# Tile 14's second layer and top network held back by twelve slots, its top network in a pair-sum bank

## What was changed

For tile 14 (HELD) alone, every piece of layer 2 and of the top network, on TensorE and on ACT, gets its slot twelve later: layer 2 in slots 382 to 390, top1 in 392 and 393, top2 in 395 and 396, top3 in 398. Its top network writes to zps[0] in place of mps. The first piece of tile 15's layer 2 waits for the copy of tile 14's r2, no longer for the copy of its y.

```diff
+HELD = TILES - 2
+HOLD = 12
...
+        def network(s, lag):
+            t, due = since(s, lag, STEP)
+            if due and t != HELD:
+                return t, True
+            t, due = since(s, lag + HOLD, STEP)
+            return t, due and t == HELD
+
+        def top_bank(t):
+            return zps[0] if t == HELD else mps
...
             def layer2(t, n):
                 if n == 0:
                     pe.wait_ge(g_copied, GROUPS * (t + 1))
-                    wait(pe, y_copied, t)
+                    if t - 1 == HELD:
+                        pe.wait_ge(r2_copied, t)
+                    else:
+                        wait(pe, y_copied, t)
...
-                    pe.matmul(mps[:, cols], wt1[:, 0, cols], gt[t % 2][:, FIELDS, :], start=True, stop=False)
+                    pe.matmul(top_bank(t)[:, cols], wt1[:, 0, cols], gt[t % 2][:, FIELDS, :], start=True, stop=False)
...
                 for n in range(L2_SLOTS):
-                    t, due = since(s, L2_FROM + n, STEP)
+                    t, due = network(s, L2_FROM + n)
                     if due:
                         layer2(t, n)
```

More of the change, by code:

```diff
@@ L372, in top1 @@
                     cols = slice(k * P, (k + 1) * P)
-                    pe.matmul(mps[:, cols], wt1[:, 0, cols], gt[t % 2][:, FIELDS, :], start=True, stop=False)
-                    pe.matmul(mps[:, cols], wt1[:, 1, cols], r2[:], start=False, stop=False)
-                    last = pe.matmul(mps[:, cols], wt1c[:, cols], dense[:, t * P:(t + 1) * P], start=False, stop=True)
+                    pe.matmul(top_bank(t)[:, cols], wt1[:, 0, cols], gt[t % 2][:, FIELDS, :], start=True, stop=False)
+                    pe.matmul(top_bank(t)[:, cols], wt1[:, 1, cols], r2[:], start=False, stop=False)
+                    last = pe.matmul(top_bank(t)[:, cols], wt1c[:, cols], dense[:, t * P:(t + 1) * P], start=False, stop=True)
                 if n == 1:
@@ L383, in top2 @@
                 for c in range(H1 // P):
-                    last = pe.matmul(mps[:, cols], wt2[:, c, cols], h1[:, c, :], start=(c == 0),
+                    last = pe.matmul(top_bank(t)[:, cols], wt2[:, c, cols], h1[:, c, :], start=(c == 0),
                                      stop=(c == H1 // P - 1))
@@ L391, in top3 @@
                 for c in range(H2 // P):
-                    last = pe.matmul(mps[0:1, 0:P], wt3[:, c, :], h2[:, c, :], start=(c == 0), stop=(c == H2 // P - 1))
+                    last = pe.matmul(top_bank(t)[0:1, 0:P], wt3[:, c, :], h2[:, c, :], start=(c == 0), stop=(c == H2 // P - 1))
                 last.then_inc(y_summed, 1)
@@ L423, in _ @@
                 for n in range(2):
-                    t, due = since(s, TOP1 + n, STEP)
+                    t, due = network(s, TOP1 + n)
                     if due:
                         top1(t, n)
-                    t, due = since(s, TOP2 + n, STEP)
+                    t, due = network(s, TOP2 + n)
                     if due:
                         top2(t, n)
-                t, due = since(s, TOP3, STEP)
+                t, due = network(s, TOP3)
                 if due:
@@ L474, in _ @@
             for s in range(SLOTS):
-                t, due = since(s, R2, STEP)
+                t, due = network(s, R2)
                 if due:
@@ L478, in _ @@
                     act.copy(r2[:], mps[:, 0:P]).then_inc(r2_copied, 1)
-                t, due = since(s, H1_AT, STEP)
+                t, due = network(s, H1_AT)
                 if due:
                     act.wait_ge(h1_summed, t + 1)
-                    act.activation(h1[:].rearrange("p a b -> p (a b)"), mps[:], ACT.Relu).then_inc(h1_made, 1)
-                t, due = since(s, H2_AT, STEP)
+                    act.activation(h1[:].rearrange("p a b -> p (a b)"), top_bank(t)[:], ACT.Relu).then_inc(h1_made, 1)
+                t, due = network(s, H2_AT)
                 if due:
@@ L486, in _ @@
                     for a in range(H2 // P):
-                        act.activation(h2[:, a, :], mps[:, a * P:(a + 1) * P], ACT.Relu,
+                        act.activation(h2[:, a, :], top_bank(t)[:, a * P:(a + 1) * P], ACT.Relu,
                                        bias=b2_sb[:, a:a + 1]).then_inc(h2_made, 1)
-                t, due = since(s, Y_AT, STEP)
+                t, due = network(s, Y_AT)
                 if due:
@@ L492, in _ @@
                     wait(act, y_out[t % 2], 16 * (t // 2))
-                    act.copy(y_tile[t % 2][:], mps[0:1, 0:P]).then_inc(y_copied, 1)
+                    act.copy(y_tile[t % 2][:], top_bank(t)[0:1, 0:P]).then_inc(y_copied, 1)
                 i, due = since(s, HIGH, FILLS)
```

## The computation

```python
e = stack([tbl_f[ids[:, f]] for f in range(39)], axis=1)      # 2048 x 39 x 16
X0 = Xi = e
for W in (W0, W1):                                            # 1521x128, 4992x128
    z = einsum('bmd,bnd->bdmn', X0, Xi).reshape(B, 16, 39 * mi)
    Xi = einsum('bdp,po->bod', z, W)                          # B x 128 x 16
    res.append(Xi)
z = concatenate(res, axis=1).sum(-1)                          # B x 256
h = concatenate([z, dense_ctx], axis=1)                       # B x 272
h = maximum(h @ W_top1 + b_top1, 0.0)                         # B x 512
h = maximum(h @ W_top2 + b_top2, 0.0)                         # B x 256
y = h @ W_top3                                                # B x 1
```

## The kernel as it stood

| what | before |
|---|---|
| times, three runs (us) | 853.16, 851.17, 853.92; median 853.16 |
| profiled execution (us) | 852.04 |
| its span (us) | 850.2 |
| TensorE matmul busy (us, share of the span) | 801.4, 94% |
| VectorE (DVE) busy | 560.9, 66% |
| ScalarE (ACT) busy | 533.9, 63% |
| GpSimd (POOL) busy | 523.3, 62% |
| chain that ended last | PE 83%, POOL 12%, issue 4% |

### One profiled run, no edit

The page is one execution under the profiler, slowest core; times in us unless marked ns, Lnnn a source line. Parts: engine busy times, 40 slices in busy tenths (PEclk is TensorE's granted clock), DMA queues, the critical chain, the costliest instruction groups (busy, mean ns, idle before and its releaser), DMA issues.

```text
span 850.2 us, 13645 instructions
## 1 busy us (share of the span) xinstructions
PE 801.4 (94%) x4960; PEld 706.5 (83%) x4960; DVE 560.9 (66%) x946; ACT 533.9 (63%) x1033; POOL 523.3 (62%) x550
## 2 busy tenths in 40 slices
PE   4737798999999999999999999999999999999997
PEld 3526587889898989899898989899898989898887
DVE  4986685576766666676757666675767666666641
ACT  3765675575757576675757576665757575765640
POOL 6777777777777777777777777777576670000000
PEclk9976999999999999999999999999999999999999
DMA  6403112121121212121121212121211211010000
GB/s 158 140 7 84 53 23 69 23 69 24 23 56 26 65 23 70 23 69 23 29 58 25 58 23 70 23 69 24 67 22 25 55 25 60 16 62 17 17 1 1
DMA packets 64073, 37.66 MB, mean 44 GB/s; under 512 B 48681, under 2 KB 60235, under 8 KB 63958
## 3 DMA queue, kind: packets, MB, share of 16 engines
q1 hardware_dynamic: 46598, 32.30, 13.6%
q0 software_dynamic: 17408, 4.49, 6.7%
HBM read 21.00 MB, written 15.74 MB: 43 GB/s over the span
## 4 chain that ended last, share of the span: by engine, by line
PE 83%; POOL 12%; issue 4%; ACT 0%; DVE 0%; DMA 0%; POOLq 0%
PE mps L364 16%; POOL emb L269 11%; PE zps L323 10%; PE x1ps L335 10%; PE x1ps L336 10%; PE x1ps L337 9%; PE gps L355 4%; PE gps L357 4%; PE gps L356 4%; PE mps L384 3%; PE x1ps L342 3%; PE zps L314 3%; PE mps L373 2%; PE mps L374 2%; PE x1ps L332 2%
## 5 line engine op out<-in xcount | busy, mean ns | idle before, releaser
L269 POOL DMA_INDIRECT emb<-tbl_dram,ids_all x544 | 522.6, 961 | 179.2 <-issue 164.6
L454 ACT ACTIVATE zh<-zps 128x512 fp32r<-128x512 f32 x384 | 228.5, 595 | 145.1 <-PE zps L323 144.1
L601 DVE TENSOR_TENSOR zl<-zps,zh 128x512 fp32r<-128x512 f32 x384 | 263.2, 685 | 58.7 <-ACT zps L455 58.2
L455 ACT ACTIVATE zps<-zps 128x512 f32<-128x512 f32 x384 | 228.3, 595 | 0.0
L620 DVE COPY gt<-gps 128x320 f32<-128x320 f32 x256 | 124.9, 488 | 137.4 <-PE gps L357 136.4
L323 PE MATMUL zps<-x2t,sel 80*128 80x512 f32 x384 | 172.0, 449 | 2.2 <-DVE x2t L595 1.1
L364 PE MATMUL mps<-gt,w_sb 128*128 128x128 f32 x1248 | 161.2, 275 | 0.6 <-DVE gt L620 0.6
L364 PEld LDWEIGHTS mps<-gt,w_sb 128*128 128x128 f32 x1248 | 156.6, 191 | 4.8 <-DVE gt L620 0.8
L335 PE MATMUL x1ps<-zh,w0h 128*128 128x512 f32 x384 | 153.5, 400 | 0.0
L336 PE MATMUL x1ps<-zh,w0l 128*128 128x512 f32 x384 | 152.9, 398 | 0.0
L337 PE MATMUL x1ps<-zl,w0h 128*128 128x512 f32 x384 | 151.2, 394 | 0.0
(11 more groups left out here) (74 smaller groups left out, 760.2 us busy)
## 6 DMA issues: line engine op xcount, KB each, us to landing
xrows<-x SPq DMA_DIRECT2D x16, 960.0 KB
xdiag<-xrows SPq DMA_DIRECT2D x256, 40.0 KB
emb<-tbl_dram,ids_all POOLq DMA_INDIRECT x544
wt<-w_top_dram SPq DMA_DIRECT2D x2, 512.0 KB
gt<-w_first_dram SPq DMA_DIRECT2D x1, 384.0 KB, 5.1
gt<-dense_t_dram SPq DMA_DIRECT2D x3, 128.0 KB
gt<-w_second_dram SPq DMA_DIRECT2D x1, 320.0 KB
gt<-tbl_dram SPq DMA_DIRECT2D x5, 62.5 KB
```

The lines of the kernel that those rows point to most:

```text
L269: pool.indirect_dma_start(emb[u][:, f, :], None, tables[f], bass.IndirectOffsetOnAxis(ap=ids_all[:, t, f:f + 1], axis=0)).then_inc(emb_in[ ...
L454: act.activation(zh[:, s % ZRING, :], src, ACT.Square).then_inc(zh_made, 1)
L455: act.activation(src, src, ACT.Square).then_inc(zf_made, 1)
L601: dve.tensor_tensor(zl[:, s % ZRING, :], src, zh[:, s % ZRING, :], ALU.subtract).then_inc(zl_made, 1)
```

## Expected

TensorE was taken to bound the kernel's end. From an average of 852.6 us (median 853.2), 2.8 us of filled idle time less 0.5 given back, net 2.3, left 850.3 to 850.9; predicted 850.6 us, range 849.0 to 852.2.

## Timing with the edit

New time over old: 0.9947, so faster.

| what | before | after |
|---|---|---|
| times (us) | 852.40 median (850.63 to 853.92, 6 runs) | 847.57 median (847.31 to 847.73, 6 runs) |
| ratio after to before | | 0.9947, 95% interval 0.9936 to 0.9959 |
| profiled execution (us), its span | 852.04, 850.2 | 847.73, 845.9 |
| TensorE matmul busy (us, share) | 801.4, 94% | 800.1, 95% |

The changed kernel was run twice more later. The second of these sets, 8 executions, gave a median of 848.66 us (846.97 to 849.47) against 851.74 us of the kernel before on the same chip: ratio 0.9964, interval 0.9952 to 0.9975. Either way the kernel is faster, by 3 to 5 us between medians.

What follows compares the result with a forecast made beforehand.

Steps and rivals of the forecast that it cites:

- Idle time of 2.8 us: Tail, 827.97 to 832.56 us: of 4.59 us, four groups of sums need 1.8, so 2.8 us are idle and fillable.
- Given back, 0.5 us: Loss allowed: 0.3 us for twelve fill slots without work that covered latencies, 0.2 us for waits inside the interleaved network.
- The strongest rival, 853.9 us: Nineteen bare slots fall to the ACT-DVE pace: 3 us lost against 2.8 won, 0.5 us new waits; slower given 0.05.
- the holes' filling: In the tail, 13 layer-2 steps (3 us) before the last sums, more between them, top1 before tile 15's layer 2.
- The time it started from: Whole kernel before: three times and the profiled execution average 852.6 us, median 853.2; the gain is subtracted from these.

## Afterwards

### Why the prediction was wrong

The prediction was 850.6 us, from 849.0 to 852.2; measured were 847.57 us, then 847.49 and 848.66 us in further runs.

The main cause of the gain is the one it gave. In the kernel before, TensorE stood idle in the way out of the last tile: 1.59 us while ACT and DVE split the last quarter's x1, and 0.50 and 0.94 us of copies to gt between and behind the last sums. The change puts tile 14's layer 2 and top1 into these holes: after it TensorE has no wait there, and 26 passes of layer 2, 2.90 us, stand in the first hole. From the same instruction in the third quarter from the end to the end of the span it took 60.3 to 60.4 us in four traces with the old order of the tail (two of them with idle matmuls put in) and 57.4 us in four with the new one: 2.9 us. That is 0.34% of the time and most of the 4.8 us between the first medians. The mechanism was right; what failed are sizes: an allowance that was not needed, and a range that left out how executions of one program differ.

**Idle time of 2.8 us.** The prediction took the 4.59 us between the end of tile 14's work and the start of tile 15's layer 2, less four groups of sums. Right: 2.9 us were won. Counting from start to start was the right way; the busy windows from 825 to 835 us show only 1.59 + 0.73 = 2.3 us idle, because the first pass after a wait counts as busy for longer than the 0.15 us of the others, by 0.24 and 0.26 us in these lines of the chain of the kernel before:

```profile
829.56 0.39 PE gps L355
...
830.83 0.41 PE gps L355
```

**Given back, 0.5 us: the step of the sum that was mis-sized.** It came to nothing. The prediction feared that twelve more slots without layer 2 would show the pace of ACT and DVE, and waits within the interleaved network. But TensorE was 5.00 of 5.00 us busy in every window from 780 to 835 us, with ACT at up to 4.73, and ACT's two long steps of tile 14's top network each had 1.8 us of layer 2 beside them on TensorE (its copy of r2 had the last sums). The profile before had shown such slots full; the allowance stood against its own evidence. It made 2.3 of what was 2.9 us, 0.6 of the 3.0 us by which 847.57 lies under 850.6.

**The strongest rival, 853.9 us.** It feared that nineteen slots in a row without layer 2 and top network fall to the pace of ACT and DVE. It did not occur: TensorE had no wait in these slots and went through them at 1.33 us a slot.

**Both parts.** The prediction gave the holes' filling to layer 2 and top1 together and put no price on the bank of its own that tile 14's top network gets. With only the top network held back, the kernel took 851.14 us against 852.01 for the kernel before, the 1.5 us hole came back, and in its profiled execution the clock was at half for about 3.4 us behind it. With both held back but the top network in the old bank, it took 850.18 us, since TensorE then stood still for its three ACT steps, 1.8 us together: the old bank costs 2.2 us of the tail.

**The time it started from, and the range: the step that put the result outside.** The prediction averaged four executions of before, 852.6 us, which lay 2.75 us apart (851.17 to 853.92), and gave a range of 1.6 us to either side as if that spread were noise about one value. It isn't. TensorE waits from near 137 us for the gathered rows of tile 2, and in some executions its granted clock then falls from 2.4 to 1.2 GHz for 3.4 us. In the profiled execution before it did, from 140.0 to 143.4 us; in the profiled one after it did not, although both programs are the same until after 789 us. From the start of the work that had waited to the same weight load behind it it took 14.46 us before and 13.02 us after, so the half clock cost 1.4 us. The kernel before showed full clock there in another execution, of 849.96 us, with 13.01 us for this stretch. Eight idle matmuls in that wait kept the clock up in the traces and brought the kernel before to 850.65 us (against 852.01, with an interval that just touches no change) and the changed kernel to 847.12 us.

The traces tie this to the whole times. An execution's time less the moment at which the work on tile 2's rows begins is 708.18 to 708.22 us in four traces of the changed kernel, with and without idle matmuls. With the old order of the tail it is 711.05 and 711.11 us in two traces at full clock, and 712.41 and 712.56 us in two with the half clock near 140 us. So three things account for the differences between these executions to within 0.2 us: the tail, 2.9 us; the clock near 140 us, 1.3 to 1.5 us; and the moment at which tile 2's rows let TensorE go on, 138.85 to 140.35 us.

So of the 4.8 us between the medians of six executions 2.9 are the tail, and some 1.9 (1.4 in the profiled pair) go with which executions happened to be drawn. The 3.0 us between 850.6 and 847.57 are then 0.6 from the allowance, 0.5 from the time it started from (850.6 + 2.3 = 852.9, where the median of six is 852.4), and 1.9 that stand in no term of the prediction. The first six of the changed kernel all lay between 847.31 and 847.73 us; eight later ones had a median of 848.66 us, 3.1 us under the kernel before on the same chip, against 2.9 from the traces.

The Trainium skill, in "TensorE: Matmul & The Clock Gate", section "What's actually happening", says that the gate lowers the clock of an idle array and that it watches in windows which run freely, without regard to the kernel's start. The traces agree with the first as far as each fall near 140 us and in the tail came behind 1.50 to 2.52 us of idle TensorE. They fit the second without proving it: the same wait of the same program ended with either clock, and 1.95 us of idle time led to half clock in one trace where 2.06 us did not in another.

What stays open: over all executions the changed kernel averages 848.0 us (18) and the kernel before 851.7 us (70, in five sets), 3.7 us apart. The 0.8 us beyond the tail may be an uneven draw of half clock and of when the gathered rows land (0.8 us later in one profiled execution of the changed kernel than in the first); that isn't shown, and no trace of the changed kernel had the half clock near 140 us. A half clock in the old tail doesn't explain it as far as is known: filling the holes of the old tail with idle work gave nothing (852.03 us against 851.62). Why the clock fell behind the 1.5 us hole when only the top network was held back, and not behind the 1.59 us hole of the kernel before, is open too.

### What to carry to other kernels

Where a software pipeline drains, look for work of the tile before that has no deadline and hold it back until the drain; it needs its own accumulation bank, or its own waits will stand where the holes were. Size the gain from start to start between two instructions that both kernels have, and don't deduct for slots that the profile shows to be full already. Compare such stretches in the traces before crediting a change with the difference of two medians: here 1.4 of the 4.3 us between the two profiled executions arose 640 us ahead of the first moved instruction. And compare where the two traces stand behind a shared wait: the kernel after came to the wait for tile 2's rows 0.8 us later, waited 0.7 us less and lost nothing by it.

### What the runs showed of the hardware

- The two kernels, the same program up to there, keep step to 0.01 us from 154 us to 789 us, and differ by 2.1 us in how they passed a single wait near 137 us: 0.7 us are a longer wait (2.52 against 1.82 us) and 1.44 us the half clock behind it.
- Half clock came after waits that had not looked costly: after 2.52 us and 1.95 us of idle TensorE near 140 us, and after 1.50 us with a second, shorter wait in the tail. It lasted about 3.4 us each of these times. Near 140 us it cost 1.3 and 1.4 us; in the tail it cost 1.6 us beside the 1.5 us of the hole itself.
- TensorE kept a slot pace of 1.33 us over nineteen slots with ACT busy for up to 4.73 of 5 us, without one wait between them.
- At full clock the stretch from the start of tile 2's turn (the passes of TensorE that waited for its rows) to the next load of the same weights, w0restr, took 12.94 to 13.02 us in eight traces of six programs; at half clock for part of it 14.33 and 14.46 us.
